# Causal self-attention on one core: the maxima pass computed for four heads at once on row tiles, in three passes

## What was changed

An item now covers four heads. Head `h` lies on partitions 32h to 32h+31 in the natural layout of the arrays, so queries and keys are also loaded in this layout (`qn`, `kn`), beside the stacked one that the second scores need. The three products are three passes that accumulate in PSUM, each of four matmuls on four row tiles. The item fills four banks, of which there is one set (before: three turning banks of one head each); the second scores have two banks instead of three. VectorE reduces four banks in one instruction off the diagonal. The keys are held in six slots of 512 tokens instead of two whole buffers, three query buffers instead of four, and loads, plan and costs are adapted.

```diff
-    PT, QR, MP, SC, AR, SR = 6, 4, 3, 3, 2, 3
-    LAG, MARGIN, EARLY = 6, 2, 10
+    PT, QR, SC, AR = 6, 3, 2, 2
+    KB_, QN, AHEAD, RR = 6, 3, 3, 4
+    LAG, MARGIN, EARLY = 1, 2, 3
...
     for w, q in CHUNKS:
-        for h in range(HG):
+        for t in range(TT):
             for block_ in range(q + 1):
-                for t in range(TT):
-                    items.append(("scores", w, q, h, t, block_))
+                items.append(("scores", w, q, t, block_))
...
-        return width_of(q, t, block_) + 150
+        return 3 * width_of(q, t, block_) * 227 / CH + 300
...
+    SPOTS = ((), (3,), (1, 3), (0, 1, 3), (0, 1, 2, 3))
+
     def parts(g):
         todo = STEPS[g]
-        return [todo[len(todo) * h // HG:len(todo) * (h + 1) // HG] for h in range(HG)]
+        n = len(todo)
+        if n > HG:
+            return [todo[n * h // HG:n * (h + 1) // HG] for h in range(HG)]
+        return [[todo[SPOTS[n].index(h)]] if h in SPOTS[n] else [] for h in range(HG)]
...
-        mp = st.psum("mp", [P, MP, BANK])
+        mp = st.psum("mp", [P, HG, BANK])
...
                     if block_ < q:
-                        dve.tensor_reduce(found, mp[:, i % MP, 0:width], AX_X, ALU.max).then_inc(item_read, 1)
+                        found = part_max[:, at, :, block_].rearrange("p (h t) -> p h t", t=TT)[:, :, t]
+                        dve.tensor_reduce(found, mp[:, :, 0:width], AX_X, ALU.max).then_inc(item_read, 1)
                     else:
-                        wait(dve, item_read, i + 1 - SR)
-                        dve.tensor_tensor_reduce(scrap[:, i % SR, 0:width], mp[:, i % MP, 0:width],
-                                                 mask_row[:, CH - width:CH], 1.0, MASKED, ALU.add, ALU.max,
-                                                 found).then_inc(item_read, 1)
+                        wait(dve, item_read, i)
+                        for h in range(HG):
+                            last = dve.tensor_tensor_reduce(scrap[:, h, 0:width], mp[:, h, 0:width],
+                                                            mask_row[:, CH - width:CH], 1.0, MASKED, ALU.add, ALU.max,
+                                                            part_max[:, at, h * TT + t, block_:block_ + 1])
+                        last.then_inc(item_read, 1)
...
                 def run_item(i):
-                    wait(pe, item_read, i + 1 - MP)
+                    wait(pe, item_read, i)
...
                     width = width_of(q, t, block_)
-                    pe.matmul(mp[:, i % MP, 0:width], qs[0:STACK, n % QR, h, t * P:t * P + P],
-                              ks[0:STACK, u, h, block_ * CH:block_ * CH + width],
-                              start=True, stop=True).then_inc(item_done, 1)
+                    for of_q, of_k in ((0, 0), (0, 1), (1, 0)):
+                        for h in range(HG):
+                            part = slice(h * DH, h * DH + DH)
+                            last = pe.matmul(mp[:, h, 0:width], qn[part, n % QN, of_q, t * P:t * P + P],
+                                             kn[part, slot, of_k, 0:width], start=(of_q + of_k == 0), stop=(of_q == 1))
+                    last.then_inc(item_done, 1)
```

More of the change, by code:

```diff
@@ L708, in stage_self @@
     for w, q in CHUNKS:
-        for h in range(HG):
+        for t in range(TT):
             for block_ in range(q + 1):
-                for t in range(TT):
-                    items.append(("scores", w, q, h, t, block_))
-                    if rows_due and len(items) >= rows_due[0][0]:
-                        items.append(rows_due.pop(0)[1])
+                items.append(("scores", w, q, t, block_))
+                if rows_due and len(items) >= rows_due[0][0]:
+                    items.append(rows_due.pop(0)[1])
         rows_due.append((len(items) + LAG, ("row", w, q)))
     items += [row for _, row in rows_due]
-    item_at = {it: i for i, it in enumerate(items)}
     row_at = {(it[1], it[2]): i for i, it in enumerate(items) if it[0] == "row"}
+    last_item = {(it[1], it[2]): i for i, it in enumerate(items) if it[0] == "scores"}
     def width_of(q, t, block_):
@@ L725, in item_cost @@
             return 300
-        _, w, q, h, t, block_ = items[i]
-        return width_of(q, t, block_) + 150
+        _, w, q, t, block_ = items[i]
+        return 3 * width_of(q, t, block_) * 227 / CH + 300
     def unit_cost(g):
@@ L731, in unit_cost @@
         width = (CH - start_of(q, k)) / CH
-        return 950 * width + 1200 * width + (860 * width if k not in summed_of(q) else 0)
+        return 950 * width + 1100 * width + (860 * width if k not in summed_of(q) else 0)
     def planned():
@@ L739, in planned @@
             rate = 0.0
-            for n in range(now + 1, min(now + QR, len(CHUNKS))):
+            for n in range(now + 1, min(now + AHEAD + 1, len(CHUNKS))):
                 due = row_at[CHUNKS[n]] + 1
@@ L745, in planned @@
             budget, todo = rate * unit_cost(g), []
-            limit = row_at[CHUNKS[min(now + QR - 1, len(CHUNKS) - 1)]] + 1
+            limit = row_at[CHUNKS[min(now + AHEAD, len(CHUNKS) - 1)]] + 1
             while done < limit and budget > item_cost(done) / 2:
@@ L760, in stage_self @@
         assert any(row_at[w, q] in todo for todo in STEPS[:first_unit[w, q]])
+    SPOTS = ((), (3,), (1, 3), (0, 1, 3), (0, 1, 2, 3))
     def parts(g):
         todo = STEPS[g]
-        return [todo[len(todo) * h // HG:len(todo) * (h + 1) // HG] for h in range(HG)]
+        n = len(todo)
+        if n > HG:
+            return [todo[n * h // HG:n * (h + 1) // HG] for h in range(HG)]
+        return [[todo[SPOTS[n].index(h)]] if h in SPOTS[n] else [] for h in range(HG)]
+    step_of = {i: g for g, todo in enumerate(STEPS) for i in todo}
+    row_put, queries_due, keys_due = {}, {}, {}
+    for n, (w, q) in enumerate(CHUNKS):
+        if n > 0:
+            at = max(step_of.get(row_at[w, q], 0), first_unit[CHUNKS[max(n - QR + 1, 0)]] + 1)
+            assert at < first_unit[w, q]
+            row_put.setdefault(at, []).append(n)
+        if n >= QN:
+            queries_due.setdefault(step_of.get(last_item[CHUNKS[n - QN]], 0), []).append(n)
+        if q == NQ - 1 and w + 1 < NW:
+            keys_due[step_of[last_item[w, q]]] = w + 1
     with ExitStack() as ctx:
         st = Stage(nc, tag, ctx)
-        ks = st.sb("ks", [P, 2, HG, S], F32R)
+        ks = st.sb("ks", [P, KB_, HG, CH], F32R)
+        kn = st.sb("kn", [P, KB_, 2, CH], F32R)
+        qn = st.sb("qn", [P, QN, 2, CH], F32R)
         qs = st.sb("qs", [P, QR, HG, CH], F32R)
@@ L774, in stage_self @@
         mask_row = st.sb("mask_row", [P, CH])
-        scrap = st.sb("scrap", [P, SR, CH], BF16)
+        scrap = st.sb("scrap", [P, HG, CH], BF16)
         part_max = st.sb("part_max", [P, 2, HG * TT, NQ])
         maxi = st.sb("maxi", [P, 2, HG * TT])
-        rows = st.sb("rows", [HG * TT, 2, P], F32R)
+        rows = st.sb("rows", [HG * TT, RR, P], F32R)
         total = st.sb("total", [P, 2, CH])
@@ L790, in stage_self @@
         ones_set = st.sem("ones_set")
-        part_loaded = [st.sem(f"part_loaded{i}") for i in range(NQ)]
+        minus_set = st.sem("minus_set")
         q_loaded = [st.sem(f"q_loaded{i}") for i in range(QR)]
-        k_loaded = [st.sem(f"k_loaded{i}") for i in range(2)]
+        k_loaded = [st.sem(f"k_loaded{i}") for i in range(KB_)]
+        qn_loaded = [st.sem(f"qn_loaded{i}") for i in range(QN)]
+        kn_loaded = [st.sem(f"kn_loaded{i}") for i in range(KB_)]
         v_loaded = [st.sem(f"v_loaded{i}") for i in range(2)]
-        row_loaded = [st.sem(f"row_loaded{i}") for i in range(2)]
+        row_loaded = [st.sem(f"row_loaded{i}") for i in range(RR)]
         item_done = st.sem("item_done")
@@ L826, in load_q @@
                               heads(kind, w, toks)).then_inc(q_loaded[n % QR], 16)
[L828 to L831, removed]
         def load_v(eng, w, tiles):
@@ L837, in load_v, with place, tokens_of, load_k @@
                                                    g * P:(g + 1) * P]).then_inc(v_loaded[w % 2], 16)
[L839 to L842, removed]
+        def place(w, block_):
+            return (w * NQ + block_) % KB_, (w * NQ + block_) // KB_ + 1
+        def tokens_of(w, q):
+            first = (w // G) * S + q * CH
+            return slice(first, first + CH)
+        def load_k(eng, w, block_, part, kind):
+            slot, _ = place(w, block_)
+            eng.dma_start(raw32(ks[part * DH:part * DH + DH, slot]),
+                          heads(kind, w, tokens_of(w, block_))).then_inc(k_loaded[slot], 16)
+        def load_kn(eng, w, block_, half):
+            slot, _ = place(w, block_)
+            eng.dma_start(raw32(kn[:, slot, half:half + 1, :]),
+                          qk[2 + half][:, w % G:w % G + 1, tokens_of(w, block_)]).then_inc(kn_loaded[slot], 16)
+        def load_qn(eng, n, half):
+            w, q = CHUNKS[n]
+            eng.dma_start(raw32(qn[:, n % QN, half:half + 1, :]),
```

(135 more changed lines are left out.)

## The computation

```python
qkv = _lin(h, attn_qkv_w, attn_qkv_b)
q, k, v = jnp.split(qkv, 3, axis=-1)
a = _attend(_heads(q), _heads(k), _heads(v), causal=True)

def _attend(q, k, v, causal):
    scale = HD ** (-0.5)
    scores = jnp.einsum('bhqd,bhkd->bhqk', q, k) * scale
    if causal:
        sq, sk = (scores.shape[-2], scores.shape[-1])
        mask = jnp.tril(jnp.ones((sq, sk), bool))
        scores = jnp.where(mask, scores, -jnp.inf)
    w = jax.nn.softmax(scores, axis=-1)
    out = jnp.einsum('bhqk,bhkd->bhqd', w, v)
```

## The kernel as it stood

| | before |
|---|---|
| median time of the runs | 3731.71 us |
| the profiled execution, its own time | 3728.4 us |
| its span | 3726.6 us |
| TensorE busy in the span | 3556.4 us (95%) |
| VectorE busy | 1885.2 us (51%) |
| ScalarE busy | 1449.3 us (39%) |
| GpSimd busy | 1207.8 us (32%) |
| moved by DMA | 286.67 MB |

### One profiled run, no edit

One profiled execution on the slowest core, in us unless ns is written; L12 is line 12 of the kernel. 1 busy time (PEld: TensorE's weight loads), 2 busy tenths in 40 slices (PEclk: granted clock), 3 DMA queues, 4 the chain that ended last, 5 costly groups with the idle time before them and its releaser, 6 DMA issues. The chain is left out here.

```text
span 3726.6 us, 56382 instructions
## 1 busy us (share of the span) xinstructions
PE 3556.4 (95%) x21224; PEld 2626.1 (70%) x21224; DVE 1885.2 (51%) x3925; ACT 1449.3 (39%) x2696; POOL 1207.8 (32%) x915
## 2 busy tenths in 40 slices
PE   7998999999999979999999999978999889999999
PEld 6886888888878844445544544437888778888887
DVE  6785433333322257666666766626777633333332
ACT  5776211111222215555555555544565441111111
POOL 4775300000221103554545445455555231000000
PEclk9999999999999979999999999999999899999999
DMA  3443211111235453313312312131222131100000
GB/s 105 125 126 120 84 46 46 46 46 51 85 128 200 176 145 81 76 43 92 86 47 78 89 45 74 27 102 55 69 80 84 57 123 47 35 34 34 34 34 23
DMA packets 227363, 286.67 MB, mean 77 GB/s; under 512 B 26390, under 2 KB 110102, under 8 KB 227120
## 3 DMA queue, kind: packets, MB, share of 16 engines
q1 hardware_dynamic: 222032, 275.52, 24.5%
q10 hardware_dynamic: 5088, 7.87, 0.8%
HBM read 173.49 MB, written 109.31 MB: 76 GB/s over the span
## 5 line engine op out<-in xcount | busy, mean ns | idle before, releaser
L1033 ACT ACTIVATE sa_pt<-sa_sc 128x512 f32<-128x512 f32 (+3 forms) x1280 | 607.8, 537 | 484.4 <-PE sa_sc L1097 478.6
L993 DVE TENSOR_REDUCE sa_part_max<-sa_mp 128x1 f32<-128x512 f32 x768 | 482.4, 682 | 155.4 <-PE sa_mp L1085 154.8
L1085 PE MATMUL sa_mp<-sa_ks,sa_qs 96*128 96x512 f32 (+3 forms) x1280 | 476.0, 391 | 28.4 <-DMA sa_qs<-qk 15.1
L1097 PE MATMUL sa_sc<-sa_qs,sa_ks 97*128 97x512 f32 (+3 forms) x1280 | 491.3, 402 | 7.9 <-ACT sa_pt L1033 5.6
L1097 PEld LDWEIGHTS sa_sc<-sa_qs,sa_ks 97*128 97x128 f32 x1280 | 238.8, 190 | 297.1 <-ACT sa_pt L1033 152.1
L1085 PEld LDWEIGHTS sa_mp<-sa_ks,sa_qs 96*128 96x128 f32 x1280 | 247.6, 194 | 120.4 <-DVE sa_part_max L993 55.1
L996 DVE CUSTOM_DVE_ANT_0 sa_scrap<-sa_mp,sa_mask_row 128x128 bf16<-128x128 f32 (+3 forms) x512 | 235.0, 486 | 175.6 <-PE sa_mp L1085 172.0
L332 ACT ACTIVATE b_ff_act_out<-b_banks,cols 128x512 f32<-128x512 f32 x128 | 88.3, 690 | 578.5 <-PE b_banks L82 578.5
L951 POOL TENSOR_TENSOR sa_acc<-sa_acc,sa_pt 128x1024 f32<-128x1024 f32 x128 | 301.7, 2381 | 20.9 <-ACT sa_pt L1033 20.0
L332 ACT ACTIVATE a_ff_act_out<-a_banks,cols 128x512 f32<-128x512 f32 x128 | 88.2, 689 | 554.0 <-PE a_banks L82 554.0
L338 DVE CAST b_ff_h_hi<-b_ff_act_out 128x512 fp32r<-128x512 f32 x128 | 73.4, 573 | 451.6 <-ACT b_ff_act_out L332 451.6
(11 more groups left out here) (243 smaller groups left out, 7761.7 us busy)
## 6 DMA issues: line engine op xcount, KB each, us to landing
sa_ks<-qk SPq DMA_DIRECT2D x90, 256.0 KB, 4.1
sa_qs<-qk SPq DMA_DIRECT2D x90, 256.0 KB, 4.6
a_ff_raw<-norm_t SPq DMA_DIRECT2D x64, 256.0 KB, 5.0
qk<-a_ff_w_hi SPq DMA_DIRECT2D x12, 1024.0 KB, 4.2
qk<-a_ff_w_lo SPq DMA_DIRECT2D x12, 1024.0 KB, 6.5
a_x_raw<-in_x_t SPq DMA_DIRECT2D x32, 256.0 KB, 3.8
a_res<-in_x SPq DMA_DIRECT2D x32, 256.0 KB, 3.8
y_a<-a_normed SPq DMA_DIRECT2D x32, 256.0 KB, 2.1
```

What stands on the lines that cost most here:

```text
L993: dve.tensor_reduce(found, mp[:, i % MP, 0:width], AX_X, ALU.max).then_inc(item_read, 1)
L1033: act.activation(pt[:, g % PT, h, start:CH], sc[:, (g * HG + h) % SC, start:CH], ACT.Exp, scale=SCALE).then_inc(exp_done, 1)
L1085: pe.matmul(mp[:, i % MP, 0:width], qs[0:STACK, n % QR, h, t * P:t * P + P], ks[0:STACK, u, h, block_ * CH:block_ * CH + width], start=Tru ...
L1097: pe.matmul(sc[:, (g * HG + h) % SC, start:CH], ks[0:STACK + 1, u, h, k * P:k * P + P], qs[0:STACK + 1, n % QR, h, start:CH], start=True, ...
```

## A guess before measuring

The prediction took TensorE's summed work to bound the self-attention stage. About +40 us of TensorE work, +25 us of bank waits and -5 to +5 us at the start stood behind 3788 us, range 3700 to 3875.

## Measured

The edit cost 7.1% of the run time.

The changed kernel takes 3997.63 us, median of 4 runs (3994.89 to 4002.93), against 3731.05 us in the runs of the kernel before beside it (3729.08 to 3735.24). The ratio is 1.0715, interval [1.0696, 1.0733]: 266.6 us slower. The whole of it lies in the self-attention stage. Its first maxima matmul starts at the same time in both (1349.38 us before, 1349.36 after). Its last store is issued at 2476.4 us before and at 2743.8 us after, 267.4 us later; what follows takes the same time in both.

The account below looks back on a forecast made before the run.

Parts of the forecast that it names:

- TensorE's own work: Self-attention stage: full items 0.95 to 1.05 us, no gain; narrow items lose; about +40 us over 320 items.
- changes of the array's shape: TensorE, twice more per unit, into and out of the row tiles: 0.2 us for both.
- the narrow items: 96 items on TensorE: twelve weight loads instead of four, each item losing 0.3 to 0.5 us.
- Waiting for the one set of banks: TensorE and VectorE on four maxima banks: 3.4 us per item against 3.4 us a unit, shorter units stall; +25 us.
- The clock: Self-attention stage, 1345 to 2470 us: TensorE's granted clock given as 0.98 before; no term for a change.
- The start: First items need only plain layouts, start a few us sooner, but run serially: -5 to +5 us.

## Review

### Why the prediction was wrong

The prediction was slower, 3788 us with a range of 3700 to 3875; measured were 3997.63 us. The direction held, the size did not. Its terms, +40 us and +25 us on 3731.71 us, add up to 3797 us; the 9 us down to 3788 have no term of their own.

Two words first. An item is the work on the maxima of four heads for one query tile and one key block, twelve matmuls into four PSUM banks. A unit is the four score matmuls of one key tile with what TensorE does between them, among it the matmuls with the values; there are 320.

**TensorE's own work, put at +40 us: the sum held, its parts did not.** The prediction read from the trace that four 0.235 us matmuls (0.94 us) would become three passes of 0.7 us in all plus changes of the array's shape, 0.95 to 1.05 us together, with 0.3 to 0.5 us more on the narrow items. Measured with the changed kernel's TensorE program and only VectorE's read cut to 64 columns: 3771.58 us, 40 us above the kernel before. That includes the two score banks in place of three, which the prediction gave no price, and a first score that starts 1.7 us later. The parts came out otherwise than put. A full item takes 0.90 us, and 0.2 us more fall on the score matmuls beside it, so that a unit takes 3.22 us for 3.06 us, 0.16 us more where 0.01 to 0.11 were put. An item of 128 columns takes 0.48 us (1902.68 to 1903.16), against about 0.24 us for its four matmuls before, so the narrow ones lose less than was put. That the sum comes to 40 us again is luck in part. Twelve matmuls at 0.235 us would be 2.82 us, so four row tiles gave 3.1 times. The Trainium skill ("TensorE: Matmul & The Clock Gate", Measured speedup vs the span model) has 3.07 times for four row tiles of 512 columns; by that, the trace agrees.

**Waiting for the one set of banks, put at +25 us: the step that failed.** The prediction had the right period, 3.4 us from item to item (measured 3.37: 1.03 us until VectorE may start, 2.29 us of reading, about 0.05 to the next item), and set it against the mean of 3.4 us per unit. A mean hides where the items stand. The plan, counting the transposes of the finished maxima as items, puts none in 46 of the 320 units, one in 209, two in 61 and three in 4. An item behind a unit's fourth score may be followed by one behind the next unit's second, 1.6 us later instead of 3.37. TensorE runs its program in order and stood 138.4 us in all, up to 2.6 us at a time, against 12.0 us in the kernel before.

**The clock, not priced at all.** The prediction took the clock of before for granted. How it falls is seen at one such place of the changed kernel, where a transpose of the maxima stands two score matmuls behind an item. Below it stands another such wait. Timeline, then the clock in windows of 5 us:

```profile
1939.48 0.97 PE L1152 MATMUL sa_mp<-sa_kn,sa_qn 32*128 32x512 f32 x12
1940.38 0.73 PE L1167 MATMUL sa_sc<-sa_qs,sa_ks 97*128 97x512 f32 x2
1942.85 0.38 PE L1139 MATMUL sa_mp<-ident,sa_maxi 128*16 128x128 f32 x1 [1.74 <-DVE sa_part_max L1057]
1943.16 1.94 PE L1185 MATMUL sa_out<-sa_pt,sa_v 128*32 128x512 f32 x8
```

```profile
1902.68 0.56 PE L1152 MATMUL sa_mp<-sa_kn,sa_qn 32*128 32x128 f32 x12 [1.75 <-DVE sa_part_max L1057]
```

```profile
core 0: us, PE busy (x), PEclk, DMA share, GB/s
1900.00:1905.00 5.00, 3.25 (x44) 1.00 0.00 0
...
1935.00:1940.00 5.00, 4.91 (x42) 1.00 0.00 0
1940.00:1945.00 5.00, 3.26 (x19) 0.76 0.58 172
1945.00:1950.00 5.00, 5.00 (x32) 0.50 0.73 191
```

TensorE idles 1.74 us, and in that wait the clock goes from 2.4 to 1.2 GHz (1.00 until 1942 us, 0.79 in the next microsecond, 0.50 in the one after). From 1945 us on TensorE is busy throughout and gets 32 instructions done in five microseconds, against 42 in the five before 1940 us; eight value matmuls last 1.94 us instead of 1.06. The wait of 1.75 us before 1902.68 us left the clock at 1.00, so not each one does it. The Trainium skill ("TensorE: Matmul & The Clock Gate", A second HAM failure mode: psum-queue depth-cycling) tells of short idle times between groups of matmuls, caused by cycling through PSUM banks, that make the clock swing between its two levels; the trace agrees, 0.91 over 800 us.

The share of the clock was not isolated by a run; it is an estimate. Cutting VectorE's read to 64 columns took away 226 us (3997.63 to 3771.58), 132.6 of them waits (138.4 less 5.8), which leaves about 93 us for the lower clock. TensorE's busy time points the same way: for the same program it is 1223.71 us over the stage with the full read and 1118.31 us with the short one, 105 us less. By the windows, TensorE was at 1.2 GHz for 2 x 0.10 x 1395 = 279 us instead of 2 x 0.02 x 1165 = 47 us, 232 us more, which costs at most half of that, 116 us. Halving the read fits too: 154 us gone, 73 of them waits, which leaves 81.

**The start, put at -5 to +5 us: outside by little.** The first score matmul starts at 1374.66 instead of 1368.0 us, 6.7 us later. The prediction let the first items start a few us sooner, but they start at the same time (1349.36 us against 1349.38 us), and then each waits for VectorE to read the one ahead of it.

**The main cause of the measured outcome.** The maxima of four heads share one set of four PSUM banks, so TensorE and VectorE take turns, 3.37 us per item, and the plan places items closer than that. TensorE waits 138.4 us for it, and in part of these waits its clock falls. With the same TensorE program and a read of 64 columns the kernel took 3771.58 us instead of 3997.63; with the read halved off the diagonal 3843.48; with the full read and at most one item in each unit, behind its fourth score, 3836.41, of which 40 us are a later start. And the kernel before, given the single set, the same way to place the items and two score banks but no row tile, took 4006.57 us. Row tiles, changes of shape and the two score banks together are the remaining 40 us.

### What to carry to other kernels

When matmuls get cheaper by filling more banks at once, count the banks on both sides: a set that is filled by one engine and emptied by the other has a period of both times added (here 1.03 + 2.29 + 0.05 us), and each point where the program touches it again must be at least that far from the last, not on average but everywhere. Compare the period with the closest pair of the program's order, and put the uses at even distances before anything else: that alone brought 161 us back here, though twelve more items ran ahead of the first unit for it. And price a wait of TensorE higher than its length, since part of the waits also took the clock down: here, by the estimate above, some 93 us for 133 us of waiting.

### What the runs showed that was not expected

- Two instead of three score banks in the kernel before cost 89 us (3820.28 us) without the clock moving from 0.98, and only 25.7 us of TensorE's waits for ScalarE show it (5.6 us before). The rest seems to lie in later starts of weight loads and matmuls, 2.27 for 2.07 us per eight matmuls.
- From 1500 to 2300 us no wait of TensorE for the maxima was longer than 2.0 us in the changed kernel, 66.0 us in 62 pieces, and the granted clock was 0.91. In the kernel with at most one item per unit they were 12.3 us in 26 pieces, none over 0.6 us, and the clock was 1.00.
- VectorE's maximum over four full banks in one instruction takes 2.29 us, against 2.49 for four single ones.
